# Binary stage and q, k, v projection in one block, the first four tiles turned during the last binary tiles

**Trace summary.** One profiled execution on the slowest core, in us unless ns is written; L12 is line 12 of the kernel. 1 busy time (PEld: TensorE's weight loads), 2 busy tenths in 40 slices (PEclk: granted clock), 3 DMA queues, 4 the chain that ended last, 5 costly groups with the idle time before them and its releaser, 6 DMA issues. The chain is left out here.

```text
span 1068.2 us, 19077 instructions
## 1 busy us (share of the span) xinstructions
PE 1020.4 (96%) x6350; PEld 636.9 (60%) x6350; DVE 762.5 (71%) x2284; ACT 564.8 (53%) x1185; POOL 280.7 (26%) x509
## 2 busy tenths in 40 slices
PE   5999999999969999969999999999999999989998
PEld 4888778887758887523444444434444444338886
DVE  4777557766457667978888988888889888413564
ACT  3544454443213333244677777667776777772342
POOL 2554895443136664540000000000000000000131
PEclk8999999999979999988999999999999999999999
DMA  8501000000012345554354443334444430000012
GB/s 264 217 2 78 2 1 1 2 2 1 1 40 66 95 113 136 125 107 96 77 82 60 62 56 44 44 42 61 61 61 61 61 51 14 2 1 1 1 69 89
DMA packets 46604, 62.61 MB, mean 59 GB/s; under 512 B 12200, under 2 KB 24872, under 8 KB 46000
## 3 DMA queue, kind: packets, MB, share of 16 engines
q1 hardware_dynamic: 44736, 60.79, 27.7%
q10 hardware_dynamic: 1776, 0.66, 0.3%
HBM read 42.16 MB, written 18.87 MB: 57 GB/s over the span
## 5 line engine op out<-in xcount | busy, mean ns | idle before, releaser
L1461 ACT ACTIVATE att_probs<-att_bank 128x512 f32<-128x512 f32 (+3 forms) x768 | 326.4, 497 | 144.8 <-PE att_bank L1351 133.6
L1591 DVE CUSTOM_DVE_ANT_0 att_bank<-att_bank,att_behind 128x128 f32<-128x128 f32 (+3 forms) x512 | 247.1, 501 | 31.4 <-PE att_bank L1317 30.4
L1347 PE MATMUL att_bank<-att_q_rows,att_k_rows 99*128 99x512 bf16 (+3 forms) x768 | 224.7, 331 | 10.3 <-DMA att_q_rows<-att_neg_turned 5.7
L1317 PE MATMUL att_bank<-att_k_rows,att_q_rows 96*128 96x512 bf16 (+3 forms) x768 | 224.3, 334 | 4.8 <-DVE att_part_max L1591 3.1
L1595 DVE TENSOR_REDUCE att_part_max<-att_bank 128x1 f32<-128x512 f32 x256 | 175.8, 687 | 10.5 <-PE att_bank L1317 8.8
L1365 PE MATMUL att_bank<-att_probs,att_v_rows 128*32 128x512 f32 (+3 forms) x1536 | 160.4, 497 | 0.0
L1317 PEld LDWEIGHTS att_bank<-att_k_rows,att_q_rows 96*128 96x128 bf16 x768 | 65.8, 98 | 154.7 <-DVE att_part_max L1591 77.5
L1347 PEld LDWEIGHTS att_bank<-att_q_rows,att_k_rows 99*128 99x128 bf16 x768 | 73.6, 98 | 80.1 <-ACT att_probs L1461 45.2
L303 PE MATMUL ffn_y_bank<-w_hi,ffn_xt_lo 128*128 128x512 f32 x256 | 109.4, 427 | 2.2 <-DVE x L537 0.9
L1351 PE MATMUL att_bank<-att_ident_b,att_causal 128*128 128x128 bf16 x512 | 108.0, 220 | 0.0
L304 PE MATMUL ffn_y_bank<-w_lo,ffn_xt_hi 128*128 128x512 f32 x256 | 101.6, 397 | 0.0
(11 more groups left out here) (166 smaller groups left out, 1766.5 us busy)
## 6 DMA issues: line engine op xcount, KB each, us to landing
att_q_rows<-q_parts SPq DMA_DIRECT2D x96, 128.0 KB, 4.3
att_k_rows<-k_parts SPq DMA_DIRECT2D x96, 128.0 KB, 7.4
q_parts<-att_parts SPq DMA_DIRECT2D x48, 128.0 KB, 2.4
k_parts<-att_parts SPq DMA_DIRECT2D x48, 128.0 KB, 2.4
x<-in_L_attn_data SPq DMA_DIRECT2D x4, 1024.0 KB, 12.8
out<-x SPq DMA_DIRECT2D x16, 256.0 KB, 2.1
raw<-in_L_ffn_W_base SPq DMA_DIRECT2D x1, 1024.0 KB, 7.9
raw_mask<-in_L_attn_mask SPq DMA_DIRECT2D x1, 1024.0 KB, 8.0
```

Source lines behind the costliest of these rows:

```text
L1317: nc.tensor.matmul(bank[:, 0:w], q_rows[buf][0:ROWS, h, i * P:(i + 1) * P], k_rows[buf][0:ROWS, h, half * D:half * D + w], start=True, sto ...
L1347: last = nc.tensor.matmul(bank[:, 0:z - a], k_rows[buf][0:ROWS + 3, h, j * P:(j + 1) * P], q_rows[buf][0:ROWS + 3, h, a:z], start=True, st ...
L1461: nc.scalar.activation(probs[j % 2][:, h, a:z], scores[n % NBANK][:, 0:z - a], ACT.Exp, scale=float(HD) ** -0.5).then_inc(exped, 1)
L1591: nc.vector.tensor_tensor_reduce(out=bank[:, 0:w], in0=bank[:, 0:w], in1=behind[:, D - w:D], scale=1.0, scalar=NEG, op0=ALU.add, op1=ALU.m ...
```

**Timings so far.**

- runs: 1073.52, 1071.82, 1073.28 us
- median: 1073.28 us
- the profiled execution: 1070.41 us
- its span, first to last instruction: 1068.2 us
- granted TensorE clock, mean over the span: 0.979 of full speed

**Reference program.**

```python
x = x + 0.5 * lora_ffn(norm(x))        # base matmul + top-2 of 8 rank-16 experts
x = x + block_sparse(norm(x))          # one 512x512 matmul + bias
x = x + 0.5 * lora_ffn(norm(x))        # the same weights again
x = x + 0.5 * binary_ffn(norm(x))      # x @ (wscale*sign(w)+wbias).T
x = x + attention(norm(x)) @ wo        # q,k,v = norm(x) @ wq,wk,wv; rotary; causal; 32 heads of 16
x = x + 0.5 * binary_ffn(norm(x))
```

**Change tried.** The first two blocks become one. `ffn_stages` no longer opens a block: it returns one function per engine, and these have become generators that yield after each tile T. `qkv_and_attention` gets them as `before`, runs each engine's loop over the 64 tiles inside its own block, and puts pieces of its own between the tiles:

```diff
+        TURN_IN = KC - 1
+        SUMMED, SCALED, TURNED, ROUNDED, SPLIT = 53, 54, 55, 56, 57
+        def ahead(T, first):
+            N = (T - first) // 2
+            return N if T >= first and (T - first) % 2 == 0 else None
+        def xt_bank(N):
+            turned = bank[4 + N] if N < SUPER else bank[N % 2]
...
 @block.sync
+            before.sync(sp)
+            sp.wait_ge(before.multiplied, 3 * TILES)
             sp.dma_start(cos[:], g.cos_in).then_inc(tables_loaded, 16)
...
 project_v
+                if N < 2:
+                    pe.wait_ge(before.x_done, 4 * TILES - 1 + N)
...
 @block.tensor
-            for N in range(SUPER):
-                turn(N)
+            for T in before.tensor(pe):
+                N = ahead(T, TURNED)
+                if N is not None and N < SUPER:
+                    turn(N)
+            pe.wait_ge(g.qkv_lo_ready, 3 * KC)
             for N in range(TILES):
-                if N + SUPER < TILES:
-                    turn(N + SUPER)
                 for m, _ in enumerate(itertools.chain(project_v(N), project_pair(N))):
+                    if m == TURN_IN and N + SUPER < TILES:
+                        turn(N + SUPER)
...
 @block.scalar
-            for N in range(SUPER):
-                round_x(N)
+            for T in before.scalar(act):
+                N = ahead(T, ROUNDED)
+                if N is not None and N < SUPER:
+                    round_x(N)
...
 @block.gpsimd
+            for T in before.gpsimd(pool):
+                if T == SUMMED - 1:
+                    nc.gpsimd.memset(eps[:], EPS)
+                    own.then_wait(pool, nc.gpsimd.memset(neg_half[:], -0.5))
+                N = ahead(T, SUMMED)
+                if N is not None:
+                    inverse_deviation(N)
+            pool.wait_ge(rstd_ready, AHEAD)
             ones_below(0)
-            for N in range(AHEAD):
-                inverse_deviation(N)
...
 @block.vector, statistics
+                dve.wait_ge(before.x_done, 3 * TILES + N + 1)
 @block.vector
-            for N in range(AHEAD + 1):
...
+            for T in before.vector(dve):
+                N = ahead(T, SUMMED)
+                if N is not None:
+                    statistics(N)
+                    own.wait(dve)
+                    mean_and_variance(N)
+                N = ahead(T, SCALED)
+                if N is not None:
+                    normalise(N)
+                N = ahead(T, SPLIT)
+                if N is not None:
+                    split(N)
```

More of the change, by code:

```diff
@@ L146, in ffn_stages @@
         hwt_lo = [sb(f"hwt_lo{p}", [P, P], F32R) for p in range(2)]
[L148 to L151, removed]
+        xt_bank = [g.bank[p][:].rearrange("p (c n) -> p c n", c=KC) for p in range(2)]
+        y_bank, expert_bank, side_bank = g.bank[2:4], g.bank[4:6], g.bank[6:8]
         ra_bank = [expert_bank[p][:, 0:E + ER] for p in range(2)]
@@ L302, in project @@
                 for c in chunks:
-                    nc.tensor.matmul(y_bank[p][:], xt_lo[p][:, c, :], g.w_hi[k][:, c, :], start=(c == 0), stop=False)
-                    nc.tensor.matmul(y_bank[p][:], xt_hi[p][:, c, :], g.w_lo[k][:, c, :], start=False, stop=False)
-                    last = nc.tensor.matmul(y_bank[p][:], xt_hi[p][:, c, :], g.w_hi[k][:, c, :],
+                    nc.tensor.matmul(y_bank[p][:], xt_lo[p][:, c, :], w_hi[k][:, c, :], start=(c == 0), stop=False)
+                    nc.tensor.matmul(y_bank[p][:], xt_hi[p][:, c, :], w_lo[k][:, c, :], start=False, stop=False)
+                    last = nc.tensor.matmul(y_bank[p][:], xt_hi[p][:, c, :], w_hi[k][:, c, :],
                                             start=False, stop=(c == KC - 1 and not lora(T)))
@@ L989, with qkv_and_attention @@
 NEG = -3.0e38
-def qkv_and_attention(nc, g):
+def qkv_and_attention(nc, g, before):
     SUPER = 4
@@ L1048, in qkv_and_attention @@
         eps = at("eps", 140.40625, [P, 1])
-        bank = [ctx.enter_context(nc.psum_tensor(f"att_bank{i}", [P, D], F32)) for i in range(8)]
-        xt_bank = [bank[p][:].rearrange("p (c n) -> p c n", c=KC) for p in range(2)]
+        bank = g.bank
         pair_bank = [[bank[4 + 2 * p + e] for e in range(2)] for p in range(2)]
@@ L1479, in _ @@
             own, made = Steps(own_pool), Steps(pool_ready)
-            nc.gpsimd.memset(eps[:], EPS)
-            own.then_wait(pool, nc.gpsimd.memset(neg_half[:], -0.5))
             def inverse_deviation(N):
@@ L1714, in program @@
         g.qkv_hi_ready = ctx.enter_context(nc.semaphore("qkv_weights_hi"))
+        g.qkv_lo_ready = ctx.enter_context(nc.semaphore("qkv_weights_lo"))
         g.arena = -(-nc.sbuf_base // 32) * 32
+        until_end = ctx.enter_context(ExitStack())
+        g.bank = [until_end.enter_context(nc.psum_tensor(f"bank{i}", [P, D], F32)) for i in range(8)]
+        sems = until_end.enter_context(ExitStack())
         with ExitStack() as until_attention:
```

73 lines of the change are left out of this document (36 added, 37 removed).

**Forecast.** TensorE (PE) sets the pace on both sides of the seam but idles at it. 14.64 (gap) - 2.15 (turns) + 1.62 (clock) = 14.1 us; 1073.28 - 14.1 = 1059.2 us, range 1056 to 1062, chance 0.86.

**After the run.** The kernel now needs 1.5% less time.

| | before | changed |
|---|---|---|
| median of the runs (us) | 1072.96 (1071.82 to 1073.52) | 1056.99 (1054.19 to 1058.76) |
| the same on a second chip | 1072.52 (1068.08 to 1073.57) | 1057.84 (1057.46 to 1058.73) |
| the profiled execution: time, span | 1070.41, 1068.2 | 1058.76, 1056.8 |

The ratio is 0.9849 (0.9828 to 0.9869): 16.0 us less by the medians, 14.1 to 18.5 by the interval. On the second chip it is 0.9868 (0.9853 to 0.9883), 14.7 us by the medians. The forecast was 14.1 less, 1059.2 as a time.

A forecast was written before the change was run, and what follows sets the result against it.

The forecast's parts named there:

- The gap goes: At the seam, the first matmul for v could start at 292.36 instead of 307.00: 14.64 us gained.
- Five turns stay: PE still does five projection turns, now inside running tiles, at 0.43 us each: 2.15 us paid.
- The clock comes back: Tile 0 of the projection no longer starts at half clock: 1.62 us gained, bounds 0 and 1.62.
- Sum 14.1: Whole gain at the seam: 14.64 - 2.15 + 1.62 = 14.1 us.
- DVE fits, the odd tiles closely: In the binary tail, DVE's added work of some 1.6 us at most fits 1.71 us idle in odd tiles.
- POOL and ACT at nothing; the memset costs nothing behind the sixth deviation: Added POOL and ACT work fits their idle; the 3.51 us memset delays nothing, or up to 3.5 us without cover.
- The normalisations collide with POOL: Rival: five early normalisations take 1.02 us, PE paying 2.4 us: 1061.6, or 1063.4 with DVE's odd tiles over; chance 0.07.
- The round trips are paid in place: Rival: DVE's added waits stall the binary tail by 19.5 us against 14.1 gained, 5.4 us slower, 1078.7; chance 0.04.
- the chain of one tile would stall the binary tiles: Step of the slower rival: statistics to split plus hand-overs, 4.05 us, stalls each of four binary tiles.
- The point from which it decides, 3.2 us: The slower rival sets in once a wait outlasts DVE's idle and PE's slack together, 1.28 + 1.96 us.
- No idle of PE over 0.3 us to the end of the projection.: Sign of being right: from 250 us to the projection's end PE never idles over 0.3 us.
- A projection tile of 8.6 us, q, k at 297.2, attention within 2 us.: Signs: no projection tile over 8.6 us, first q, k matmul about 297.2 instead of 311.33, attention's span within 2 us.

The follow-up runs named there:

- the run with the turns twice: Changed kernel with each of the four early turns done twice in a row into the same bank: 1059.74 us.
- the repeated pair: Changed kernel and kernel before, each run and profiled again without an edit: 1057.84 us and 1072.05 us.
- the runs with more work for DVE: Changed kernel with one or two more statistics instructions on DVE in each of the last eleven binary tiles: 1056.74 us with one, 1061.07 with two.
- lockstep: Changed kernel with statistics, power, normalisation, turn, round and split of a projection tile all hung on the same binary tile: 1062.51 us.
- filling the gap: Kernel before with unread matmuls on PE at the seam, 22 ahead of the first turn and five behind each of the first three: 1071.64 us.
- filling the opening of attention: Changed kernel with 30 unread matmuls on PE in the wait at the opening of attention: 1054.22 us.

**Why the prediction was right, and where it was not.**

- *The gap goes, 14.64 us.* So it was: 0.23 us from the last binary matmul to the first for v, no wait of PE.
- *Five turns stay, 2.15.* 0.44 from the start of one turn to that of the next, 0.44 in the run with the turns twice. Reading the price in the first stage held to a hundredth.
- *The clock comes back, 1.62.* 1.52 from tile 0 by itself. The clock is 1.00 across the seam.
- *Sum 14.1.* 14.02 and, from the repeated pair, 13.92. The medians fell by more, 16.0 and on the second chip 14.7. Some 0.3 us of the difference lies outside the span; the rest no stretch of the profiles shows, and the forecast has no term for it.
- *DVE fits, the odd tiles closely.* One of them (split at 276.48) didn't fit and PE's slack took it up, as the text had allowed. With 0.69 us more in every tile it still costs nothing; with 1.38 in each it costs 2.67.
- *POOL and ACT at nothing; the memset costs nothing behind the sixth deviation.* Held for time. But the step looked only at the seventh deviation behind the memset on POOL, and the one that met it was the sixth normalisation, on DVE, with 2.13 us (0.55 where the memset stands elsewhere).
- *The normalisations collide with POOL* (0.07). In the changed kernel five take 0.54. Where some were made to collide, DVE took 1.8 or 1.9 us more and the price was 0, while the rival had 2.4 us of it paid in full by PE: the slack that the forecast set against this is the reason, as the runs with more work for DVE show. The Trainium skill, page "SBUF — State Buffer", section "Who interferes with whom", says that whoever comes second waits until the other's instruction is over. The traces agree where POOL's instruction is a long one: the normalisation ends 0.28 us after the memset's end in both places (298.89 after 295.10 + 3.51; 272.80 after 269.01 + 3.51). They do not agree where it is a power of one column: by the trace's starts the normalisation comes second there, at 270.69 against 270.56, and it is the power that takes 0.15 us more.
- *The round trips are paid in place* (0.04, slower). The step "the chain of one tile would stall the binary tiles", 4.05 us for each, was wrong by far: in lockstep the change loses 5.93, not 19.5, and would still be faster than before. Only the part up to the normalisation stops PE, less what PE has left of its tile. The point from which it decides, 3.2 us, was wrong too: PE can be stopped at the turn itself, without a binary split being late.
- *"No idle of PE over 0.3 us to the end of the projection."* Missed: 0.73 us at 418.39, for the maxima of attention that begin in the last projection tiles. Before had 0.62 there, so the change adds some 0.3 (0.91 against 0.62 in all).
- *A projection tile of 8.6 us, q, k at 297.2, attention within 2 us.* 8.65 from turn to turn (8.61 before); 298.43 and 297.27, the first with the late load stage; from the first mask matmul of attention to the first turn of the last stage 493.44 us in the first profile of before, 495.41 in the second, 494.77 and 495.73 after. Against the first profile the last is 2.3 longer; against the second 0.3. What differs is the clock, which comes out otherwise each time. In all fourteen profiles attention takes 493.1 to 493.6 us where the granted clock is at its lower level for 10 to 14 us of it, and 494.7 to 496.0 where it is there for 16 to 21; the two profiles of before stand one in each group.

**What to carry to other kernels.**

At a seam of two stages, put down the ramp of the second as a chain, and hang each link on another tile of the first stage's tail: links that would stand in a row then cost only what they occupy on the bounding engine (here 0.44 us a turn). Before that, look for the one instruction that an idle engine has ahead of the chain; moving POOL's memset took 3.2 of 14 us with one line. For small differences compare a way between two events of the trace, not spans: it repeated to 0.1 us where executions differed by 2 and more.

**What the runs showed of the hardware that was not expected.**

- A normalisation on DVE beside a POOL memset that only writes (three rows of 4096) took 2.13 and 2.41 us instead of 0.54; beside a POOL sum of whole tiles 1.33 and 1.54. Started 0.13 us inside a power of one column it kept its 0.54, and the power took 0.70 instead of 0.55.
- Short stops of PE, four of 1.2 us with some 7 us between them, left the granted clock at 1.00 (lockstep); the wait of 6.32 us in the earlier trace rows did not.
- A clock that is kept up at one place is not simply kept as time: filling the gap gave 2.07 us at the seam, lost 1.1 of it by the end of the projection, and left a change of the whole too small to tell from nothing, while filling the opening of attention gave 2.7 in its profile and 3.5 in the median.
